# Attention phase: GpSimd issues the loads of query and key stacks and values, two images ahead, in place of SyncE

## The edit

The loads of `qs`, `ks` and `vals` leave SP and go to GpSimd. GpSimd issues those of images 0 and 1 after its constants are set, and those of image m + 2 once the attention of image m is complete and its rows are normalised (`normed`), ahead of the scatters of image m. SP keeps the position rows, the images `x` and the results. The one semaphore of a buffer's inputs becomes two: `stacks_loaded` (TensorE waits for it at the first step of an image) and `x_loaded` (VectorE waits for it at the first addition). The loads themselves, 25 an image, have the same sizes and addresses.

```diff
-        inputs_loaded, stored = [sem(f"inputs{b}_loaded") for b in range(2)], sem("stored")
+        x_loaded, stored = [sem(f"x{b}_loaded") for b in range(2)], sem("stored")
+        stacks_loaded = [sem(f"stacks{b}_loaded") for b in range(2)]
...
-        INPUTS = (2 * 3 * HEADS + 2) * 16
+        STACKS = (2 * 3 * HEADS + 1) * 16
...
         def _(sp):
-            for h in range(HEADS):
-                load_q(0, 0, h)
-            for h in range(HEADS):
-                load_k(0, 0, h)
-            load_v(0, 0)
-            sp.dma_start(x[0][:], x_dram[0]).then_inc(inputs_loaded[0], 16)
+            sp.dma_start(x[0][:], x_dram[0]).then_inc(x_loaded[0], 16)
...
-                if not is_last(n):
-                    if s in LOAD_Q_AT:
-                        load_q(n + 1, 1 - b, LOAD_Q_AT.index(s))
-                    if s in LOAD_K_AT:
-                        load_k(n + 1, 1 - b, LOAD_K_AT.index(s))
-                    if s == LOAD_V_AT:
-                        load_v(n + 1, 1 - b)
...
         def _(pool):
+            def load_stacks(n):
+                b = n % 2
+                for h in range(HEADS):
+                    for j, half in enumerate((0, 1, 0)):
+                        pool.dma_start(raw(qs[b][j * DH:(j + 1) * DH, h, 0:T]), q_dram[n, half, h * DH:(h + 1) * DH, :]).then_inc(stacks_loaded[b], 16)
+                for h in range(HEADS):
+                    for j, half in enumerate((0, 0, 1)):
+                        pool.dma_start(raw(ks[b][j * DH:(j + 1) * DH, h, :]), k_dram[n, half, h * DH:(h + 1) * DH, :]).then_inc(stacks_loaded[b], 16)
+                pool.dma_start(vals[b][:].rearrange("p t h d -> p (t h d)"), v_dram[n]).then_inc(stacks_loaded[b], 16)
+
+            load_stacks(0)
+            load_stacks(1)
...
                 pool.wait_ge(normed, 2 * m + 2)
+                if m + 2 < NB:
+                    load_stacks(m + 2)
                 pool.wait_ge(placed, m + 1)
...
         def _(dve):
-                        dve.wait_ge(inputs_loaded[at[1]], uses(at[0], at[1], INPUTS))
+                        dve.wait_ge(x_loaded[at[1]], uses(at[0], at[1], 16))
...
         def _(pe):
-                    pe.wait_ge(inputs_loaded[b], uses(n, b, INPUTS))
+                    pe.wait_ge(stacks_loaded[b], uses(n, b, STACKS))
```

More of the change, by code:

```diff
@@ L839, in _ @@
             sp.wait_ge(setup_ps, 2)
-            sp.dma_start(x[1][:], x_dram[1]).then_inc(inputs_loaded[1], 16)
+            sp.dma_start(x[1][:], x_dram[1]).then_inc(x_loaded[1], 16)
             def slot(n, b, s):
@@ L859, in slot @@
                     sp.wait_ge(stored, 16 * n)
-                    sp.dma_start(x[1 - b][:], x_dram[n + 1]).then_inc(inputs_loaded[1 - b], 16)
-                if not is_last(n):
-                    if s in LOAD_Q_AT:
-                        load_q(n + 1, 1 - b, LOAD_Q_AT.index(s))
-                    if s in LOAD_K_AT:
-                        load_k(n + 1, 1 - b, LOAD_K_AT.index(s))
-                    if s == LOAD_V_AT:
-                        load_v(n + 1, 1 - b)
+                    sp.dma_start(x[1 - b][:], x_dram[n + 1]).then_inc(x_loaded[1 - b], 16)
             image_loop(sp, slot)
```

## What the kernel has to compute

```python
B, S, D = inputs.shape                     # 16, 1024, 128
H = NUM_HEADS; dh = D // H                 # 4 heads of 32
q = (x @ Wq + bq).reshape(B, S, H, dh)
k = (x @ Wk + bk).reshape(B, S, H, dh)
v = (x @ Wv + bv).reshape(B, S, H, dh)
p = (pe @ Wpos).reshape(S, H, dh)
content_score = jnp.einsum('bshd,bthd->bhst', q + u_bias, k)
pos_score = rel_shift(jnp.einsum('bshd,thd->bhst', q + v_bias, p))
attn = jax.nn.softmax((content_score + pos_score) / np.sqrt(D), axis=-1)
ctx = jnp.einsum('bhst,bthd->bshd', attn, v).reshape(B, S, D)
return ctx @ Wout + bout
```

## Where the time went without the edit

| | us |
|---|---|
| time, median of 3 runs (lowest to highest) | 3937.32 (3935.76 to 3938.26) |
| the profiled execution's own time | 3940.72 |
| its span | 3938.7 |
| PE busy | 3178.1 (81%) |
| DVE busy | 2721.6 (69%) |
| ACT busy | 2201.7 (56%) |
| POOL busy | 743.6 (19%) |
| queue q1 (hardware, issued by SP) | 273382 packets, 985.62 MB, 72.0% |
| queue q0 (software, issued by GpSimd) | 17280 packets, 33.87 MB, 2.3% |

### One profiled run, no edit

One profiled execution on the slowest core, in us unless ns is written; L12 is line 12 of the kernel. 1 busy time (PEld: TensorE's weight loads), 2 busy tenths in 40 slices (PEclk: granted clock), 3 DMA queues, 4 the chain that ended last, 5 costly groups with the idle time before them and its releaser, 6 DMA issues. The chain is left out here.

```text
span 3938.7 us, 80297 instructions
## 1 busy us (share of the span) xinstructions
PE 3178.1 (81%) x29652; PEld 2467.8 (63%) x29652; DVE 2721.6 (69%) x5162; ACT 2201.7 (56%) x3568; POOL 743.6 (19%) x869
## 2 busy tenths in 40 slices
PE   4798898898465588888888888888888884899993
PEld 2556555556355366776777667776676773777772
DVE  4777877876444377777777777777777774677763
ACT  2455555555244266666666665666666662677760
POOL 1000000000000002122121121211212214466660
PEclk8999999999777699899888988889999987999995
DMA  2445445445376799999999999999999983677758
GB/s 56 128 146 184 134 142 184 135 142 175 117 277 235 267 368 343 341 349 344 334 344 336 359 334 323 344 335 355 353 330 346 341 315 113 230 231 238 241 187 342
DMA packets 291011, 1023.87 MB, mean 260 GB/s; under 512 B 51620, under 2 KB 57520, under 8 KB 281574
## 3 DMA queue, kind: packets, MB, share of 16 engines
q1 hardware_dynamic: 273382, 985.62, 72.0%
q0 software_dynamic: 17280, 33.87, 2.3%
HBM read 486.25 MB, written 489.85 MB: 248 GB/s over the span
## 5 line engine op out<-in xcount | busy, mean ns | idle before, releaser
L1094 DVE CUSTOM_DVE_ANT_0 att_skewed<-att_score_ps,att_skewed 128x1024 f32<-128x1024 f32 x512 | 625.3, 1221 | 260.6 <-issue 236.5
L956 ACT ACTIVATE att_skewed<-att_skewed,att_neg_max 128x1024 f32<-128x1024 f32 x512 | 588.8, 1150 | 356.6 <-DVE att_neg_max L1094 355.9
L1212 PE MATMUL att_turn_ps<-att_ident,att_skewed 128*128 128x128 f32 x4096 | 592.5, 291 | 111.8 <-ACT att_skewed L956 109.7
L947 ACT ACTIVATE att_rows<-att_wide_ps 128x1152 f32<-128x1152 f32 x512 | 574.1, 1121 | 174.8 <-PE att_wide_ps L1176 173.5
L1212 PEld LDWEIGHTS att_turn_ps<-att_ident,att_skewed 128*128 128x128 f32 x4096 | 494.8, 149 | 278.4 <-ACT att_skewed L956 240.0
L1102 DVE COPY att_turned<-att_turn_ps 128x1024 f32<-128x1024 f32 x512 | 625.0, 1221 | 27.7 <-PE att_turn_ps L1212 27.2
L1176 PE MATMUL att_wide_ps<-att_ps,att_qs 98*128 98x128 f32 (+3 forms) x1920 | 454.0, 359 | 47.6 <-issue 25.8
L911 POOL DMA_INDIRECT expert_rows<-att_expert_rows,att_place x256 | 247.5, 967 | 790.4 <-DVE att_place L1052 706.2
L1204 PE MATMUL att_score_ps<-att_ks,att_qs 96*128 96x512 f32 x1024 | 378.7, 453 | 20.8 <-DVE att_neg_max L1094 19.5
L1176 PEld LDWEIGHTS att_wide_ps<-att_ps,att_qs 98*128 98x128 f32 x1920 | 325.3, 209 | 103.3 <-issue 61.5
L152 POOL DMA_INDIRECT expert_parts<-exp_parts,exp_rows x284 | 300.7, 1059 | 198.3 <-ACT exp_parts L183 132.3
(11 more groups left out here) (257 smaller groups left out, 5470.3 us busy)
## 6 DMA issues: line engine op xcount, KB each, us to landing
skewed_rows<-att_rows SPq DMA_DIRECT2D x512, 576.0 KB, 5.6
att_skewed<-skewed_rows SPq DMA_DIRECT2D x512, 512.0 KB, 7.2
expert_rows<-conv_pad SPq DMA_DIRECT2D x144, 520.0 KB, 11.0
exp_weights<-split_weights SPq DMA_DIRECT2D x71, 1028.0 KB, 7.1
att_qs<-queries SPq DMA_DIRECT2D x192, 128.0 KB
att_ks<-keys SPq DMA_DIRECT2D x192, 128.0 KB
exp_rows<-expert_rows SPq DMA_DIRECT2D x71, 260.0 KB, 2.8
sum_part<-expert_parts SPq DMA_DIRECT2D x32, 512.0 KB, 8.6
```

What stands on the lines that cost most here:

```text
L947: act.activation(rows[s % ROWS][:], wide_ps[:, 0:WIDE], ACT.Copy).then_inc(wide_read, 1)
L956: act.activation(skewed[r % RING][:], skewed[r % RING][:], ACT.Exp, bias=neg_max[:, k:k + 1], scale=-1.0, accum_out=sums[:, k:k + 1]).then ...
L1094: dve.tensor_tensor_reduce(skewed[r % RING][:], score_ps[:], skewed[r % RING][:], -SCALE, 3.0e38, ALU.add, ALU.min, neg_max[:, k:k + 1]).t ...
L1212: last = pe.transpose(turn_ps[:, t * P:(t + 1) * P], skewed[r % RING][:, t * P:(t + 1) * P], ident[:])
```

## On the chip

The edit cost 1.0% of the run time.

| | us |
|---|---|
| before, median of 8 runs (lowest to highest) | 3935.82 (3926.19 to 3938.26) |
| after, median of 8 runs (lowest to highest) | 3974.42 (3968.18 to 3980.06) |
| ratio, 95% interval | 1.0102 (1.0090 to 1.0114) |
| the profiled execution's own time, and its span | 3975.72, 3973.4 |

A forecast was written before the change was run, and what follows sets the result against it. The prediction took the DMA engines to be nearly full in the attention steps. From 3937 us it took 15 us (1 us an image) and added 7 us at the start: 3929 us, range 3895 to 3975.

The forecast's parts named there:

- The issue rate of GpSimd: GpSimd's burst of 25 loads an image: 1.27 us an issue, as for indirect ones, so 32 us and 110 GB/s.
- The cost of a second issuer: Attention images with loads on GpSimd: no cost term for skewed rows beside them; 1 us an image won, 15 in all.
- What the waits were worth: VectorE's waits for skewed rows, 66 us over 15 images: about 4 us an image, a quarter of it won back.
- DMA share as a bound: Attention steps, 1350 to 3300 us: DMA engines nearly full, share 1.00 at 377 GB/s, 1.01 at 366 with loads.
- The start: Start of the attention: GpSimd's 25 loads end near 1348 us, VectorE went on at 1342.33; about 7 us lost.
- The strongest way to the slower side: Ten steps of each image: burst makes skewed rows late, 2 us an image, 3974 us with the start; slower given 0.35.

## Review

### Why the prediction was wrong

**The result.** The change made the kernel 1.0% slower (ratio 1.0102, 1.0090 to 1.0114; 3974.42 us against 3935.82). I forecast 3929 us, slightly faster. The time lies just inside the range, but on the other side.

**The main cause** is that GpSimd issues all 25 loads of an image, 3.67 MB, within 12.3 us. While they drain, the writes and reads of the skewed position rows take 11.2 and 10.7 us to land in place of 7.0 and 7.9 in the same steps before the change (medians of one image). A read is due three steps after its issue, which were 9.1 and 10.5 us for the reads of steps 19 and 20 before the change. Now these reads came after 11.8 and 13.6 us (medians of 14 images), so VectorE waits 3.8 us an image in steps 22 and 23, where it waited 0.2, and the two steps take 10.40 us, not 7.21. With the same loads by GpSimd, but one group a step, these steps took 6.86 us and the kernel 1.0027 times the time before (1.0016 to 1.0038): by pace alone about three quarters of the loss came back by the ratios, two thirds by the length of an image.

**Step by step.**

- *The issue rate of GpSimd: the step that failed.* I took 1.27 us for an issue, from the indirect ones, so 32 us and 110 GB/s for a burst (3.67 MB in 32 us are 115). A plain load takes 0.49 us: 12.3 us and 300 GB/s. Paced at one group a step, which is close to the rate that I had assumed, the loads cost 0.9 us an image more than before the change; the burst cost 2.5. So this step explains 1.6 us an image.
- *The cost of a second issuer: put at nothing, and it failed too.* At the pace that I had assumed I forecast 1 us an image won; the paced kernel lost 0.9. SP with the same pace in the same steps came out 0.3 us an image below the kernel before, no clear gain. So even with the right issue rate the sum would have had the wrong sign: I had no term for the skewed rows that come later beside GpSimd's loads, 1.2 us an image.
- *What the waits were worth: the mechanism was there, smaller than the waits.* VectorE's waits on skewed rows, 66 us before the change, I counted as 4 us an image that might come back, and took a quarter. With the loads of images 2 to 15 left out, 56 us of these waits vanished and an image gained 1.07 us. Many of the waits were covered by others: those of steps 17 to 19 (2.2 us an image, by the timeline) went, yet steps 17 and 18, where the routing takes TensorE, took 12.38 us with them and 12.82 without any loads. Nor was SP's own queue worth much. A write that SP issued late behind its loads (one of image 4 went out 0.9 us after ScalarE had copied the rows) was made good in the next step (step 14: 4.12 to 3.74 us after the change, step 15: 2.53 to 2.91). Outside steps 22 and 23 the change did win 0.7 us an image, near the 1 us of the sum.
- *DMA share as a bound.* I read a share of 1.00 as full engines that give nothing back. Yet eight of nine steps from 3 to 11 are equal within 0.01 us with and without the change, and an image without any load is only 1.07 us shorter. Such steps are paced by the engines' chain, with skewed rows that land within their slack. A share of 1.00 didn't mean that throughput set the time.
- *The start: size near, reason wrong.* I forecast 7 us lost, because GpSimd ends its loads late. It lost 5.5 us, but by the copies of the position stacks, which landed 9.7 us after their last issue behind the two bursts; with the second burst put off 5.9 us, and before the change 1.5 us. And I left out that image 0 then has no loads beside it: 7.0 us won there, more than the start lost.
- *The strongest way to the slower side* was named rightly: skewed rows late in the steps of the burst, 2 us an image, 3974 us. It measured 2.48 us an image. I held it less likely since I had sized the burst at 110 GB/s. Its spread was wrong: not ten steps a little late, but two steps, 1.6 us each. And that its 3974 us meets the measured 3974.42 is luck in part: 34.7 us were lost in images 1 to 14, not 30, the start and image 0 together won 1.5 us where it had 7 lost, and 4.3 us of the profiled difference lie ahead of the attention and are not the change's.

**Does the issuer matter?** A little. SP at the same pace in the same steps took 0.9997 (0.9982 to 1.0012) of the time before, GpSimd 1.0027; 1.2 us an image lie between them. The Trainium skill, DMA: Bandwidth & Descriptors, section "Issuing engines are not separate DMA queues", says that DMAs of all issuing engines run on the same 16 DMA engines and interleave, and that issuing from several saves only the issuers' time. The traces agree that no bandwidth was won: with GpSimd's loads one group a step, the read of step 21 on SP's queue landed after 10.6 us, and after 8.4 with SP's own loads (medians of 14 images). That read is late for step 24, which is 1.16 us longer, nearly the whole difference. Whether it is late because GpSimd's loads of that step go out beside it, where SP's go out behind it, or because there is a second queue, stays open.

**Does the form of the loads matter?** The same bytes as loads of 96 partitions, in the same burst, took the kernel to 1.0077 (1.0059 to 1.0094), against 1.0102 (1.0090 to 1.0114) with loads of 32. Steps 22 and 23 fell from 10.40 to 9.54 us, but step 21 rose by as much, so steps 21 to 23 lost 3.3 us an image with either form: no effect of the form on the backlog is shown. The Trainium skill, SBUF — State Buffer, section "Door 1: The DMA port swizzle", has a transfer to 32 partitions reach 8 of 16 ports, with about 218 GB/s at most. No run here shows one such transfer by itself. The trace of the narrow burst, loads and skewed rows together, shows 205 to 287 GB/s in most slices, and the wide one about 280, so the ports aren't the main reason for the backlog.

**Not settled:** the 3.1 us that the last image is shorter, and how large a burst passes unharmed between 12 loads (no loss) and 25. A burst of all loads issued by SP wasn't tried, so how much of the loss a burst from SP's own queue would cause is open too.

### What to carry to other kernels

A cheap issue is no virtue for prefetches: when the DMA engines are full, what reaches them far ahead of its need must be paced, by a wait on the consumer's own progress, so that it doesn't delay the transfers whose latency the pipeline counts on. Where the engine that issues those transfers can issue the prefetches too, behind them, leave them there: paced alike, GpSimd's loads cost 1.2 us an image more than SP's. Price an issue from the same kind of DMA, since a plain one cost GpSimd 0.49 us and an indirect one 1.27. Look for a loss step by step: the sum of the waits fell by 7 us here while the kernel lost 39. And before you count a wait as a gain, ask step by step whether something else would end there too: here 56 us of waits were worth 15.

### What the runs showed of the hardware

- Issuing a plain load of 32 x 4 KB takes GpSimd 0.49 us, about the 0.46 us of SP at the start of the attention; this was taken for slower by far.
- With a burst on GpSimd's queue and a few transfers on SP's, nearly two thirds of the DMA engines' time (64.8% to 38.4%) went to the burst, and a write on the other queue landed after 11.2 us, against 7.0 in the same steps with SP's loads and 5.1 in steps without loads.
- The total rate fell during the burst, from over 400 GB/s just behind it to 205 to 287 in most slices of it, at a full share, so a share of 1.0 stands for quite different rates.
